# Two graph attention layers: half of the first layer norm's row tiles are normalised on ScalarE instead of VectorE

### Which function is being tuned?

```python
def _layernorm(x, axis=-1, eps=1e-5):
    m = jnp.mean(x, axis=axis, keepdims=True)
    v = jnp.var(x, axis=axis, keepdims=True)
    return (x - m) / jnp.sqrt(v + eps)
...
    # layer 0: q = h * 64 ** -0.5 per head
    h = jnp.maximum(_layernorm(x, axis=-1), 0.0)
    scores = jnp.einsum('hnd,hmd->hnm', q, k)
    scores = jnp.where(adj > 0, scores, NEG_FILL)
    attn = jax.nn.softmax(scores, axis=-1)
    x = x + jnp.einsum('hnm,hmd->hnd', attn, vv)      # heads side by side
    # layer 1: h @ W per head, scores leaky_relu(f2[:, None] + f1[None, :])
    h = jnp.maximum(_layernorm(x, axis=-1), 0.0)
    x = x + _L1_gnn_ref(h, adj, W, a)
```

### What does the change do?

`statistics` makes one more column per row, `shift` = -mean x rstd. In `prepare0` VectorE normalises the even tiles as before. ScalarE normalises the odd ones with one activation, Identity, with `shift` as the bias and `rstd` as the scale of each row. In ScalarE's order the normalise of tile t + 3 stands ahead of the Relu of tile t (t even), and the square root of a span stands ahead of the first normalise that needs it. TensorE waits for either of two semaphores.

```diff
-def statistics(nc, eng, s, span, st, mean, work, rstd):
+def statistics(nc, eng, s, span, st, mean, work, rstd, shift=None):
...
     eng.wait_ge(s["rstd"], span + 1)
+    if shift is not None:
+        nc.vector.scalar_tensor_tensor(out=shift[:, t], in0=mean[:, t], scalar=-1.0, in1=rstd[:, t], op0=ALU.mult,
+                                       op1=ALU.mult).then_inc(s["shift"], 1)
...
             for t, (ahead, span) in enumerate(stats_order()):
-                if t >= 4:
-                    dve.wait_ge(s["tq"], t - 3)
-                nc.vector.tensor_scalar(xn[:, t % 4, :], x_all[:, t, :], mean[:, t:t + 1], rstd[:, t:t + 1],
-                                        ALU.subtract, ALU.mult).then_inc(s["xn"], 1)
+                if t % 2 == 0:
+                    if t >= 4:
+                        dve.wait_ge(s["tq"], t - 3)
+                    nc.vector.tensor_scalar(xn[:, t % 4, :], x_all[:, t, :], mean[:, t:t + 1], rstd[:, t:t + 1],
+                                            ALU.subtract, ALU.mult).then_inc(s["xn"], 1)
                 for t2 in ahead:
                     stats(t2)
                 if span is not None:
-                    statistics(nc, dve, s, span, st, mean, work, rstd)
+                    statistics(nc, dve, s, span, st, mean, work, rstd, shift)
...
+            def normalise(t):
+                for n, (a, b) in enumerate(SPANS):
+                    if a <= t < b:
+                        act.wait_ge(s["shift"], n + 1)
+                if t >= 4:
+                    act.wait_ge(s["tq"], t - 3)
+                nc.scalar.activation(xn[:, t % 4, :], x_all[:, t, :], ACT.Identity, bias=shift[:, t:t + 1],
+                                     scale=rstd[:, t:t + 1]).then_inc(s["xn_odd"], 1)
+
             std(0)
-            for t, (_, span) in enumerate(stats_order()):
+            normalise(1)
+            for t in range(NT):
+                if t % 2 == 0 and t + 3 < NT:
+                    for n, (a, _) in enumerate(SPANS):
+                        if n and t == a - 2:
+                            std(n)
+                    normalise(t + 3)
                 act.wait_ge(s["tq"], t + 1)
                 if t >= 16 and t % 4 == 0:
                     act.wait_ge(q_out[t // 4 % 4], 16)
                 nc.scalar.activation(q_st(t, 1), tq[:, t % 4:t % 4 + 1, :], ACT.Relu).then_inc(s["q_made"], 1)
-                if span is not None:
-                    std(span)
...
-                pe.wait_ge(s["xn"], t + 1)
+                pe.wait_ge(s["xn_odd" if t % 2 else "xn"], t // 2 + 1)
```

More of the change, by code:

```diff
@@ L104, in prepare0 @@
     rstd = sbuf("a_rstd", [P, NT], F32)
-    s = {n: sem("a_" + n) for n in ("stats", "norm", "std", "rstd", "xn", "tq", "q_made")}
+    shift = sbuf("a_shift", [P, NT], F32)
+    s = {n: sem("a_" + n) for n in ("stats", "norm", "std", "rstd", "shift", "xn", "xn_odd", "tq", "q_made")}
     x_got = [sem(f"a_x_in{c}") for c in range(len(SPANS))]
@@ L129, in _ @@
                 stats(t)
-            statistics(nc, dve, s, 0, st, mean, work, rstd)
+            statistics(nc, dve, s, 0, st, mean, work, rstd, shift)
             for t, (ahead, span) in enumerate(stats_order()):
-                if t >= 4:
-                    dve.wait_ge(s["tq"], t - 3)
-                nc.vector.tensor_scalar(xn[:, t % 4, :], x_all[:, t, :], mean[:, t:t + 1], rstd[:, t:t + 1],
-                                        ALU.subtract, ALU.mult).then_inc(s["xn"], 1)
+                if t % 2 == 0:
[3 more added lines that the diff above has]
+                                            ALU.subtract, ALU.mult).then_inc(s["xn"], 1)
                 for t2 in ahead:
```

### What did one profiled run look like?

One profiled execution on the slowest core, in us unless ns is written; L12 is line 12 of the kernel. 1 busy time (PEld: TensorE's weight loads), 2 busy tenths in 40 slices (PEclk: granted clock), 3 DMA queues, 4 the chain that ended last, 5 costly groups with the idle time before them and its releaser, 6 DMA issues. The chain is left out here.

```text
span 4828.6 us, 140754 instructions
## 1 busy us (share of the span) xinstructions
PE 4688.2 (97%) x46341; PEld 2729.3 (57%) x46594; DVE 4564.0 (95%) x5242; ACT 3867.7 (80%) x6406; POOL 1208.0 (25%) x5135
## 2 busy tenths in 40 slices
PE   6999999999999999999897999999999999999999
PEld 3444444444444444444444666666666666666666
DVE  8999999999999999999788999999999999999998
ACT  5888866666666666666536999999999999999999
POOL 2555555555555555555300000000000000000000
PEclk8999999999999999999998999999999999999999
DMA  8555543323423234233332111322124111242120
GB/s 333 177 182 184 181 118 79 73 66 84 102 67 85 65 85 102 65 75 77 85 123 112 67 71 59 137 78 78 59 77 138 64 73 59 76 139 78 59 76 26
DMA packets 257486, 474.81 MB, mean 98 GB/s; under 512 B 52064, under 2 KB 150880, under 8 KB 232848
## 3 DMA queue, kind: packets, MB, share of 16 engines
q1 hardware_dynamic: 257424, 474.07, 32.5%
HBM read 406.42 MB, written 67.57 MB: 98 GB/s over the span
## 5 line engine op out<-in xcount | busy, mean ns | idle before, releaser
L796 ACT ACTIVATE b_z<-b_z,b_nm 128x1024 f32<-128x1024 f32 x1024 | 1166.7, 1140 | 534.9 <-POOLq L605 534.1
L747 DVE CUSTOM_DVE_ANT_0 b_z<-b_s_ps,mask 128x1024 f32<-128x1024 f32 x1024 | 1205.5, 1213 | 154.6 <-PE b_s_ps L628 154.0
L1149 ACT ACTIVATE d_z<-d_z,d_mx 128x1024 f32<-128x1024 f32 x1024 | 1174.8, 1147 | 37.2 <-DVE d_mx L1102 22.3
L1182 ACT ACTIVATE d_pt<-d_t_ps 128x1024 f32<-128x1024 f32 x1024 | 1041.2, 1017 | 32.0 <-PE d_t_ps L1019 32.0
L1019 PE MATMUL d_t_ps<-ident,d_z 128*128 128x128 f32 x8192 | 1035.0, 277 | 9.1 <-ACT d_z L1149 7.0
L628 PE MATMUL b_s_ps<-b_k,b_q 64*32 64x512 f32 x16384 | 1019.3, 598 | 11.2 <-DMA b_q<-queries 7.0
L1019 PEld LDWEIGHTS d_t_ps<-ident,d_z 128*128 128x128 f32 x8192 | 884.8, 141 | 215.2 <-issue 173.8
L1035 PE MATMUL d_o_ps<-d_pt,v 128*64 128x256 f32 x8192 | 997.7, 385 | 0.6 <-ACT d_pt L1182 0.6
L759 DVE STREAM_TRANSPOSE b_z<-b_z 128x1536 f32<-128x1536 f32 x512 | 908.3, 1774 | 4.9 <-ACT b_z L796 4.9
L1084 DVE SCALAR_TENSOR_TENSOR d_z<-d_f_low,f,d_f_bc 128x3072 f32<-128x3072 f32 x256 | 874.2, 3415 | 2.1 <-DMA d_f_low<-f 2.1
L1102 DVE CUSTOM_DVE_ANT_0 d_z<-d_z,mask,d_mx 128x3072 f32<-128x3072 f32 x256 | 873.5, 3412 | 0.2 <-DVE d_z L1084 0.2
(11 more groups left out here) (92 smaller groups left out, 3049.6 us busy)
## 6 DMA issues: line engine op xcount, KB each, us to landing
mask<-masks SPq DMA_DIRECT2D x128, 1024.0 KB, 6.7
mask<-masks SPq DMA_DIRECT2D x384, 256.0 KB, 6.8
b_adj<-in_adj SPq DMA_DIRECT2D x32, 2048.0 KB, 9.6
masks<-mask SPq DMA_DIRECT2D x128, 256.0 KB, 4.1
b_q<-queries SPq DMA_DIRECT2D x256, 64.0 KB, 2.4
d_f_bc<-f SPq DMA_DIRECT2D x8, 2048.0 KB, 7.0
d_f_low<-f SPq DMA_DIRECT2D x8, 1536.0 KB, 10.8
b_k<-in_keys SPq DMA_DIRECT2D x8, 1024.0 KB, 5.7
```

What stands on the lines that cost most here:

```text
L747: nc.vector.tensor_tensor_reduce(out=z[:, sl, g, :], in0=s_ps[:, bank:bank + 2, :].rearrange("p b n -> p (b n)"), in1=mask[:, slot, g, :], ...
L796: nc.scalar.activation(z[:, sl, g, :], z[:, sl, g, :], ACT.Exp, bias=nm[:, sl, g:g + 1], accum_out=rs[:, sl, g:g + 1]).then_inc(s["exp"], 1)
L1149: nc.scalar.activation(zc, zc, ACT.Exp, bias=mx[:, v8, 1:2], scale=-1.0, accum_out=rs[:, v8, e:e + 1]).then_inc(s["exp"], 1)
L1182: nc.scalar.activation(pt[:, b % PT - 1:b % PT + 1, :], t_ps[:, b % 4 - 1:b % 4 + 1, :], ACT.Copy).then_inc(s["evac"], 1)
```

### How long did it take before?

| what | value |
|---|---|
| median of 3 runs | 4828.98 us (4828.24 to 4835.78) |
| the profiled execution's own time | 4830.41 us |
| its span | 4828.6 us |
| TensorE (matmul) busy | 4688.2 us, 97% |
| VectorE busy | 4564.0 us, 95% |
| ScalarE busy | 3867.7 us, 80% |
| GpSimd busy | 1208.0 us, 25% |
| bytes moved by DMA | 474.81 MB, mean 98 GB/s |

### What was expected?

VectorE was taken as the gapless engine of the first preparation, with full DMA engines absorbing most of its 4 to 5 us saving; 4828.98 - 1 gave 4828.0 us, range 4822.5 to 4832.5.

### Faster or slower?

The kernel needs nearly the same time, 0.13% more.

| | before | after |
|---|---|---|
| median | 4831.10 us (22 runs, 4827.66 to 4835.78) | 4836.36 us (22 runs, 4834.77 to 4842.04) |
| ratio | | 1.0013, 95% interval 1.0007 to 1.0019 |
| profiled execution, its span | 4830.41, 4828.6 us | 4841.21, 4839.1 us |

The changed kernel is 5.3 us slower. The profiled execution of the changed kernel is one of its longer ones, 4.9 us above its median, so its span is farther from the old one than the medians are.

A forecast was written before the change was run, and what follows sets the result against it.

The forecast's parts named there:

- within 0.2%: Whole kernel: time changed by at most 0.2% (0.2% is 9.7 us) either way, chance 0.94.
- the base: Whole kernel: the starting time of 4828.98 us from which the forecast subtracted its gain.
- a gain that didn't come: Second unit's start: what remains of the saving after the queries wait, 0 to 2 us, likeliest 1 us.
- the full DMA engines swallow the saving: Second unit's wait for its queries: grows from 7 to about 11 or 12 us, swallowing most of the saving.
- the saving of the preparation: First preparation: sixteen normalises leave VectorE, so it should end some 4 to 5 us earlier.
- The price of 0.60 us for each of ScalarE's three passes: First preparation: ScalarE's passes for two tiles take 1.8 us against VectorE's 1.65.
- behind it VectorE and TensorE work as before: After the second unit's start: both engines work unchanged, no further term in the sum.
- the rival: Four restarts in preparation: Relu behind a normalise stores queries later, about 1.5 us each, +6 to 4835 us; no separate chance.

The follow-up runs named there:

- less DMA: Third and fourth adjacency loads cut to a quarter (512 KB instead of 2 MB each), in both kernels: 4833.17 us with the change, 4829.44 us without it.

### Why was the prediction wrong in its time?

The forecast was 4828.0 us with a range to 4832.5, no change beyond 0.2%; measured were 4836.36 us against 4831.10, slower by 0.13% (0.07 to 0.19%). The chance put on "within 0.2%" was well placed, the range wasn't. Of the 8.4 us between forecast and measurement 2.1 us are the base, a median of three runs that 22 runs put at 4831.10 us; 1.0 us is a gain that didn't come, and 5.3 us are the slowdown.

The main cause of the slowdown is that GpSimd's chain of row maxima, which sets the pace of the units in which masks are made, got about 3 us longer: one of its copies per unit waits behind an instruction of VectorE, and waits longer in the changed kernel. The rest, about 2 us, is a page of TensorE's code that came late.

**Right: the full DMA engines swallow the saving.** The step said that the second unit of the attention waits for its queries behind a backlog of DMA, so that an earlier end of the preparation only makes this wait longer. In the changed kernel the first product came 2.8 us earlier, the wait grew from 7.02 to 9.21 us and the second unit started 0.5 us earlier. The run of the old kernel in which VectorE only skipped most of the odd tiles' normalise shows it without anything else: preparation over 3.4 us earlier, wait 9.41 us, time 4830.06 against 4829.72 us. One detail was wrong: the load of these queries was not issued 4 to 5 us earlier. SyncE issues it when the last queries have been stored, and these stores stood in the same backlog, so it was issued at 64.42 us against 63.83, after a wait for stores of 4.1 us instead of 1.7.

**Too large: the saving of the preparation.** Forecast were 4 to 5 us, measured 2.8. VectorE finished 6.9 us earlier, but ScalarE only 2 us, at 56.33 us, and became the last. The Relu of tile 28 waited 3.24 us until a store of queries, itself in the full DMA, had freed the buffer. The forecast had no such wait. It isn't ScalarE's new work that makes it: with most of VectorE's normalise of the odd tiles cut in the old kernel, and ScalarE as before, it is there too, 2.30 us long, and ScalarE ends at 55.79 us. The price of 0.60 us for each of ScalarE's three passes was low as well, since its normalise takes 0.82 us from SBUF and only the Relu from PSUM 0.60. It cost nothing in the end, since the saving was absorbed anyway.

**Wrong: "behind it VectorE and TensorE work as before".** This is the step that failed. The sum ended at the second unit's start and took the rest of the program as fixed. Two things behind it changed. Their sizes below come from the traces.

- *A late page of TensorE's code, about 2 us.* TensorE stood still for 4.32 us in the middle of a row of weight loads at 85.8 us and then ran at 0.50 of its clock until 94 us. Sixteen instructions put in front moved the stall 16 instructions up the code. With 160 in front it stood some 94 further down, so two such edges lie some 254 apart. And a 16 KB packet of an instruction queue started at 87.5 us, in the stall, where the old kernel had got its packet at 71.5 us; in all four runs of the changed kernel where the stall was looked at, TensorE went on 2.3 to 2.7 us after such a packet's start. A stall made with 30 semaphore increments in the old kernel at the same point cost 3.5 us in time (4833.27 against 4829.72 us, ratio 1.0006, 0.9996 to 1.0016, not clear of the noise) and 2.6 us by the trace. After the first units, at 142 us, the changed kernel's trace was 4.8 us behind the old one, and that of the variant with sixteen instructions in front 2.1 us. The Trainium skill, page "Runtime: NRT & Kernel Launch", section "Instruction fetch mechanics", says that instructions come by DMA in blocks of 256 while the engine executes the block before, and that crossing an edge is mostly hidden. The 256 agree with the 254 of the traces; hidden it wasn't here, at DMA shares of 1.0 and about 400 GB/s, and with 3 MB less to move the stall was 0.99 us.
- *GpSimd's copies under VectorE's mask instruction, about 3 us: the main cause of the measured slowdown.* In the first 32 units, where the masks are made, GpSimd's chain of row maxima (about 4.4 us four times in a unit of 18.5 us) leaves no room. One of its 0.18 us copies per unit meets VectorE's mask instruction and lasts until that ends: 0.96 to 1.00 us in the old kernel from 279 to 580 us, 1.05 to 1.08 and 1.21 to 1.22 us in turn in the changed one. From 300 to 580 us that sums to 17.0 us against 14.6. Over the 16 units from 292 to 587 us GpSimd's work and the short idle times between its own instructions fill the whole stretch, 295.2 us in the old kernel and 298.3 us in the changed one; these copies make 2.7 us of the difference, and the distance of the traces (how much later the changed kernel issues the same load) grows by 2.9 us. Between 291 and 692 us it grows by 3.5 us in the changed kernel, and by 3.1 to 3.8 us in its variants with 16 increments, with 160 in front, with 160 behind the preparation and with less DMA. It doesn't grow in the old kernel with less DMA, with the stall or with VectorE's normalise cut. With less DMA in both, where the stall is 0.99 us long, the two kernels are still 3.7 us apart (4833.17 against 4829.44 us). With the mask instruction cut short in both, no copy is stretched under it, the growth is gone, and the two take 4818.74 and 4817.95 us, 0.8 us apart instead of 5.3. The Trainium skill, page "SBUF — State Buffer", section "SBUF: two separate sides", says that VectorE and GpSimd share a pair of ports, and that a GpSimd instruction, or one of VectorE in a two-port mode or with two inputs from SBUF, holds the pair for its whole length if it starts first. The traces agree, with the copy ending 0.03 to 0.05 us behind VectorE's instruction; in which mode this instruction runs no run here shows.

**Wrong: the mechanism of the rival.** The strongest way to the other side was priced at 4835 us, near the measured time, by queries that are stored later. They were not what cost the time: the last stores were about 0.6 us later than before (the load behind them was issued at 64.42 us against 63.83), yet the second unit started 0.5 us earlier. The number was right by chance.

**Left open.** Why the page comes at 82 to 88 us in the changed kernel and at 69 to 72 us in the old one isn't settled. It is not the earlier end of the preparation (in the run with that alone it came at 69.0 us and there was no stall), so ScalarE's new work and another place of the code in memory remain; no run tells them apart. Nor is it known what keeps the changed kernel in the pattern with the longer copies. The old kernel has the same pattern from 204 to 260 us and leaves it; the changed one doesn't. The stall isn't the reason: put alone into the old kernel it made no growth (distance 2.8 us at 142 us, 2.6 us at 692 us), and with 160 increments behind the preparation the changed kernel had no stall and its distance grew by 3.8 us all the same. In that run the growth isn't the stretched copies alone: they are 0.97 to 0.99 and 1.18 to 1.19 us in turn, 16.1 us from 300 to 580 us, and GpSimd's other instructions of the same 16 units take about 1 us more than in the old kernel, for a reason that isn't known. The 0.8 us between the two kernels with the short mask instruction are less than the 3.5 us that their two traces are apart, which have the late page and some 2 us of spread between single executions in them; and with the short mask instruction TensorE has no gap left (150.00 of 150 us busy), which can hide a small loss. So the split into 2 and 3 us is one of traces, good to a microsecond or so.

### What carries over to other kernels?

Work taken off the busiest engine of a stage was worth nothing here, because the DMA engines are full through that stage and into the next: look at the DMA share of the stretch and at the first wait for a load or a store behind it before adding up engine time. A change of 5 us in the first per cent of a program moves the phase of all that follows, so a forecast to 0.1% needs a range that holds what a tightly coupled loop can gain or lose by falling into another order; here that was 3 us. An idle time that the profile calls "issue", in the middle of a group of like instructions, can be a late page of code: putting some instructions in front and seeing it move by just as many tells it from a wait for data in one run. And to find the engine that sets the pace of a loop, add up its busy time and the short idle times between its own instructions: here GpSimd, with about half of the stretch busy, filled all of it.

### What did the runs show of the hardware that was not expected?

- TensorE's code comes in pages whose edges lie some 254 instructions apart by two of the runs, and with full DMA engines such an edge in straight-line code cost idle times of 4.32, 3.43 and 2.78 us, each followed by products at a granted clock of 0.50 to 0.60 in the next four microseconds.
- A semaphore increment on TensorE takes some 0.15 us: 160 of them in a row filled 24.3 us. (In the changed kernel TensorE is idle 5.6 us at that point anyway, and the increments run in that time too.)
- A 128x512 activation of ScalarE with scale and bias per row took 0.82 us from SBUF to SBUF, the Relu from PSUM 0.60 us.
- GpSimd's copy of 32x2 elements takes 0.18 us alone and up to 1.24 us under VectorE's 1.2 us mask instruction, and ends 0.03 to 0.05 us behind it.
